# A paged-attention and adapter kernel: loops written out, row indices, page loads and gathers moved

**Profile.** The page is one execution under the profiler, slowest core; times in us unless marked ns, Lnnn a source line. Parts: engine busy times, 40 slices in busy tenths (PEclk is TensorE's granted clock), DMA queues, the critical chain, the costliest instruction groups (busy, mean ns, idle before and its releaser), DMA issues. The chain is left out here.

```text
span 1467.4 us, 32046 instructions
## 1 busy us (share of the span) xinstructions
PE 1410.2 (96%) x9304; PEld 1255.5 (86%) x9304; DVE 1029.0 (70%) x2344; ACT 911.0 (62%) x2166; POOL 833.8 (57%) x1127
## 2 busy tenths in 40 slices
PE   5999999999999999999999999989999989999999
PEld 3878888878999999999999999987888867877787
DVE  8989999708999999989999998966233223344324
ACT  5878888737888888878888887865224033232321
POOL 6646566547787787777878777727100055463500
PEclk8999999999999999999999999999999999999999
DMA  5222325287898889888888987948440053264311
GB/s 170 87 87 115 143 86 199 79 304 238 278 298 280 270 267 288 289 267 270 271 286 286 297 276 243 285 182 326 187 161 12 0 201 116 70 196 133 116 51 58
DMA packets 194528, 284.96 MB, mean 194 GB/s; under 512 B 17441, under 2 KB 153377, under 8 KB 188962
## 3 DMA queue, kind: packets, MB, share of 16 engines
q1 hardware_dynamic: 163490, 184.27, 38.4%
q0 software_dynamic: 30976, 99.90, 20.2%
HBM read 240.06 MB, written 44.04 MB: 194 GB/s over the span
## 5 line engine op out<-in xcount | busy, mean ns | idle before, releaser
L850 PE MATMUL ps<-probs_t,v_pages 128*128 128x128 f32 x2048 | 273.3, 277 | 4.8 <-DMA v_pages<-in_v_rows,v_rows_now 2.9
L901 ACT ACTIVATE probs<-probs,low 128x544 f32<-128x544 f32 x256 | 192.1, 750 | 112.2 <-DVE low L945 110.0
L850 PEld LDWEIGHTS ps<-probs_t,v_pages 128*128 128x128 f32 x2048 | 251.3, 193 | 8.8 <-DMA v_pages<-in_v_rows,v_rows_now 3.1
L938 DVE TENSOR_TENSOR k_lo<-k_pages,k_hi 128x576 fp32r<-128x576 f32 x256 | 198.5, 776 | 43.9 <-ACT k_hi L878 43.9
L121 PE MATMUL ps<-k_hi,q_lo 128*128 128x272 f32 x512 | 172.1, 336 | 16.2 <-DVE k_lo L938 7.8
L945 DVE CUSTOM_DVE_ANT_0 probs<-ps,mask 128x544 f32<-128x544 f32 x256 | 182.9, 714 | 0.0
L932 DVE TENSOR_SCALAR probs<-probs,inv 128x544 f32<-128x544 f32 x256 | 149.2, 583 | 38.4 <-PE ps L123 4.8
L878 ACT ACTIVATE k_hi<-k_pages 128x576 fp32r<-128x576 f32 x256 | 170.6, 667 | 4.8 <-DMA k_pages<-in_k_pages 3.9
L121 PE MATMUL ps<-w_qkv_hi,x_lo 128*128 128x512 f32 x384 | 160.3, 417 | 9.7 <-POOL w_qkv_lo L606 8.3
L223 POOL DMA_INDIRECT v_pages<-in_v_rows,v_rows_now x128 | 130.4, 1018 | 58.5 <-issue 31.6
L210 POOL DMA_INDIRECT k_pages<-in_k_pages,k_rows_now x128 | 130.4, 1019 | 55.2 <-issue 29.3
(11 more groups left out here) (158 smaller groups left out, 3260.6 us busy)
## 6 DMA issues: line engine op xcount, KB each, us to landing
k_pages<-in_k_pages SPq DMA_DIRECT2D x384, 128.0 KB
q_scratch<-k_pages SPq DMA_DIRECT2D x8, 2048.0 KB, 7.3
q<-q_scratch SPq DMA_DIRECT2D x32, 512.0 KB
o_scratch<-o_t SPq DMA_DIRECT2D x32, 512.0 KB
o_in<-o_scratch SPq DMA_DIRECT2D x16, 1024.0 KB, 8.8
w_qkv<-in_w_qkv SPq DMA_DIRECT2D x11, 1024.0 KB, 8.9
w_gu<-in_w_gu SPq DMA_DIRECT2D x22, 512.0 KB, 4.1
k_pages<-k_scratch SPq DMA_DIRECT2D x64, 128.0 KB
```

The costliest lines, as they stand in the source:

```text
L850: nc.tensor.matmul(dst, vg[n][:, c, h * D:h * D + D], pt[b][:, c, :], start=(c == 0), stop=False)
L901: nc.scalar.activation(p[:, :], p[:, :], ACT.Exp, bias=low[b][:, 0:1], scale=-1.0, accum_out=tot[b][:, :]).then_inc(exp_done, 1)
L938: nc.vector.tensor_tensor(k_lo[j % RING][:, :, :], kg[n][:, :, h, :], k_hi[j % RING][:, :, :], ALU.subtract)\
```

**Starting point.**

- time, median of 3: 1468.07 us (1467.19 to 1468.63)
- the profiled execution's own time: 1469.24 us
- its span in the profile: 1467.4 us
- instructions: 32046
- TensorE matmul (PE) busy: 1410.2 us, 96%
- TensorE weight load (PEld) busy: 1255.5 us, 86%
- VectorE (DVE) busy: 1029.0 us, 70%
- ScalarE (ACT) busy: 911.0 us, 62%
- GpSimd (POOL) busy: 833.8 us, 57%
- mean granted TensorE clock: 0.986 of full speed
- DMA: 284.96 MB, mean 194 GB/s

**Task.**

```python
x = x + attention(x, Wq, Wk, Wv, Wo, q_norm_w, k_norm_w, k_cache, v_cache, block_table, cache_seqlens)
x = x + gated_mlp(x, W_gate, W_up, W_down, A_*, B_*, lora_indices)
x = x + scattered_lora(x, A, B, adapter_ids)
x = x + labeler_linear(x, labeler_index, W, lora_A, lora_B_w)

def attention(x, ...):                         # x: (32, 32, 512) float32
    q = rope(rmsnorm(x @ Wq.T, q_norm_w), pos) # 32 query heads of 128
    k = rope(rmsnorm(x @ Wk.T, k_norm_w), pos) # 8 key heads of 128
    v = x @ Wv.T
    k_all = concat([k_cache[block_table].reshape(bsz, 512, HK, D), k], axis=1)
    v_all = concat([v_cache[block_table].reshape(bsz, 512, HK, D), v], axis=1)
    scores = where(valid, einsum('bqhd,bkhd->bhqk', q, k_all) / sqrt(128), -1e30)
    return einsum('bhqk,bkhd->bqhd', softmax(scores), v_all).reshape(bsz, seqlen, HQ * D) @ Wo.T

def gated_mlp(x, ...):                         # 1376 hidden, rank-16 adapters by sequence
    gate = x @ W_gate.T + 0.5 * (x @ A_gate[i].T) @ B_gate[i].T
    up   = x @ W_up.T   + 0.5 * (x @ A_up[i].T) @ B_up[i].T
    act = silu(gate) * up
    return act @ W_down.T + 0.5 * (act @ A_down[i].T) @ B_down[i].T

def scattered_lora(x, ...):  return (x @ B[adapter_ids].T) @ A[adapter_ids].T   # rank 16, one of 64 by sequence
def labeler_linear(x, ...):  return x @ W.T + 0.5 * (x @ lora_A[labeler]) @ lora_B_w.T   # rank 32
```

**Modification.** The loops over pairs in project_qkv and attend are written out, so each step's waits are on constants. The key tables are built in four parts among the steps of the second pair, and the row indices after the last pair. The first sequence's direct page loads are issued ahead of the stores of projected values, as soon as the ninth tile's store is done. The second sequence's value gather goes from the start of attend to the end of GpSimd's part of project_qkv; its buffer (v_pages1) now lives from the start and lends its space to sq, turned and normed. In the last pair of attend, the loads of the output weights wait for the last value gather. Three of the four b_gu gathers of the tail's first half are issued in project_out, into buffers w_out0 and o_in0, which now stay; the third gate weight tile of the first half is split ahead of the first activation.

```diff
...
@@ -170,6 +170,7 @@
         "k": [sb(f"k_pages{n}", [P, NPP + 2, HK, PSIZE]) for n in range(2)],
         "q": [sb(f"q_{n}", [P, HK, P]) for n in range(2)],
         "v0": sb("v_pages0", [P, KCH, HK * D]),
+        "v1": sb("v_pages1", [P, KCH, HK * D]),
         "vn": [sb(f"v_new{n}", [P, HK * D]) for n in range(2)],
         "pn": [sb(f"probs_new_t{n}", [P, P]) for n in range(2)],
...
@@ -244,7 +246,8 @@
         table = lambda n: kv["v0"][:, n, :].rearrange("p (t d) -> p t d", t=TILES)
         cos_w, sin_w = [table(0), table(1)], [table(2), table(3)]
-        sq = [sb(f"sq{n}", [P, BANK]) for n in range(2)]
+        part = lambda i: kv["v1"][:, i // 2, i % 2 * BANK:i % 2 * BANK + BANK]
+        normed, turned, sq = [part(n) for n in range(4)], [part(4 + n) for n in range(2)], [part(6 + n) for n in range(2)]
         ss = [sb(f"ss{n}", [P, HPT]) for n in range(2)]
...
@@ -291,13 +292,10 @@
         V_BANKS = (6, 7, 0, 1)
         ident = t["c"][:, C_ID:C_ID + P]
-        def pairs(eng, body, later=lambda: None):
-
-            body(0, True, 0)
-            later()
-            with eng.Fori(1, PAIRS_Q) as it:
-                body(it, False, 0)
-            body(PAIRS_Q, False, 1)
+        def pairs(eng, body):
+
+            for it in range(PAIRS):
+                body(it, it == 0, it // PAIRS_Q)
...
                 store(PAIRS * 2 - 2, 0)
-                LATE = 2
-                BY_STEP = 2
-                steps = -(-KLOAD // BY_STEP) + 1
+                sp.wait_ge(st_out[0], PAIRS * 16)
+                sp.wait_ge(tab_in, 16)
+                for j in range(KLOAD):
+                    load_page(sp, a, t, kv, 0, 0, j)
                 for n in range(2 * TILES):
                     tile, col = n % TILES, n // TILES * BANK
                     sp.wait_ge(v_copied, n + 1)
                     sp.dma_start(s["v"][tile * P:tile * P + P, col:col + BANK], v_st[n % 4]).then_inc(v_out[n % 4], 16)
                     if n == 1:
                         store(PAIRS * 2 - 1, 1)
-                    if n == LATE:
-                        for b in range(2):
-                            sp.wait_ge(st_out[b], PAIRS * 16)
-                        sp.wait_ge(tab_in, 16)
-
-                    b, i = (n - LATE) // steps, (n - LATE) % steps
-                    if n >= LATE and b < 1:
-                        if i == 0:
-                            load_new(sp, s, kv, b, b)
-                        for j in range((i - 1) * BY_STEP, min(i * BY_STEP, KLOAD)):
-                            if j >= 0:
-                                load_page(sp, a, t, kv, b, b, j)
-                assert steps + LATE <= 2 * TILES
+                    if n == 5:
+                        sp.wait_ge(st_out[1], PAIRS * 16)
+                        load_new(sp, s, kv, 0, 0)
             @block.tensor
...
-                    then(last)
-
-                tables(0, -SCALE)
+                def table_part(kind, f, i):
+                    h, sine = i // 2, i % 2
+                    wgt = normw[:, kind, (h ^ sine) * half:(h ^ sine) * half + half].unsqueeze(1)
+                    dst = (sin_w if sine else cos_w)[kind][:, :, h * half:h * half + half]
+                    return nc.vector.scalar_tensor_tensor(out=dst, in0=trig[:, 1 - sine, :, :], scalar=-f if sine and not h else f,
+                                                          in1=wgt.to_broadcast([P, TILES, half]), op0=ALU.mult, op1=ALU.mult)
+
+                for i in range(4):
+                    last = table_part(0, -SCALE, i)
+                then(last)
+                KEY_TABLES = {6: 0, 9: 1, 12: 2, 15: 3}
...
-
-                    tables(1, 1.0)
+                        if it == 1 and j in KEY_TABLES:
+                            last = table_part(1, 1.0, KEY_TABLES[j])
+                            if KEY_TABLES[j] == 3:
+                                then(last)
+
+                def rows():
                     nc.vector.scalar_tensor_tensor(
                         out=kv["iv"][:, :].rearrange("p (b c) -> p b c", b=BATCH), scalar=float(PSIZE),
                         in0=ints[:, I_TAB:I_KTAB].rearrange("p (b c) -> p b c", b=BATCH),
                         in1=con[:, C_VROW:C_ID].unsqueeze(1).to_broadcast([P, BATCH, KCH]), op0=ALU.mult, op1=ALU.add)
-                    nc.vector.tensor_scalar(kv["ik"][:, :], ints[:, I_KTAB:I_SEQT], float(D), col(C_PART), ALU.mult, ALU.add)
+                    nc.vector.tensor_scalar(kv["ik"][:, :], ints[:, I_KTAB:I_SEQT], float(D), col(C_PART), ALU.mult, ALU.add)\
+                      .then_inc(rows_done, 1)
                     nc.vector.tensor_scalar(t["i1"][:, :], ints[:, I_L1:I_LG], float(RANK), col(C_R16), ALU.mult, ALU.add)
...
                 for n in range(2):
                     nc.vector.memset(kv["vn"][n][:, :], 0.0)
                     nc.vector.memset(kv["pn"][n][:, :], 0.0)
@@ -629,21 +622,24 @@
                 for c in range(CH):
                     rest(PAIRS, 1, c)
-                pool.wait_ge(mul_done, QK_STEPS)
+                pool.wait_ge(rows_done, 1)
                 gather_values(nc, pool, a, t, kv, kv["v0"], 0, 0)
                 for n in range(2):
                     pool.wait_ge(st_out[n], PAIRS * 16)
                 for n in range(2):
                     gather_keys(nc, pool, a, t, kv, n, n)
-
-
-def out_weights(nc, sem, ctx):
-
-
-    sb = lambda name, shape, dt=F32: ctx.enter_context(nc.sbuf_tensor(name, shape, dt, side="right"))
+                pool.wait_ge(tr_done, QK_STEPS)
+                gather_values(nc, pool, a, t, kv, kv["v1"], 1, 1)
+
+
+def out_weights(nc, sem, kept, ctx):
+
+
+    sb = lambda name, shape, n: (ctx if n else kept).enter_context(nc.sbuf_tensor(f"{name}{n}", shape, F32, side="right"))
+    w0, o0 = sb("w_out", [P, REP, HID], 0), sb("o_in", [P, BATCH, REP, SEQ], 0)
     return {
-        "w": [sb(f"w_out{n}", [P, REP, HID]) for n in range(2)],
-        "o": [sb(f"o_in{n}", [P, BATCH, REP, SEQ]) for n in range(2)],
+        "w": [w0, sb("w_out", [P, REP, HID], 1)],
+        "o": [o0, sb("o_in", [P, BATCH, REP, SEQ], 1)],
         "o_st": [sem(f"o_st{n}") for n in range(2)],
         "w_in": [sem(f"w_out_in{n}") for n in range(2)],
...
@@ -715,11 +711,8 @@
         def pairs(eng, body, last=False):
-            body(0, True, False)
-            with eng.Fori(1, PAIRS - last) as it:
-                body(it, False, False)
-            if last:
-                body(PAIRS - 1, False, True)
+            for it in range(PAIRS):
+                body(it, it == 0, last and it == PAIRS - 1)
...
@@ -761,6 +754,7 @@
                             store(it - 1, n)
                     if last:
+                        sp.wait_ge(v_in[1], PAIRS * 16 * KCH)
                         for n in range(2):
                             load_out_w(sp, a, wo, n, n)
...
@@ -806,7 +800,6 @@
                 for j in range(Q_AHEAD):
                     split_q(0, j)
-                gather_values(nc, pool, a, t, kv, vg[1], 1, 1)
                 pairs(pool, body, last=True)
...
@@ -1023,6 +1016,10 @@
                 gather_table(nc, pool, a, tf, "a_gu")
                 gather_table(nc, pool, a, tf, "a_down")
+                pool.wait_ge(lo_done, (HK - 1) * PER_K)
+                for g in range(3):
+                    gather(nc, pool, a, tf, tf["b_gu"][g], "b_gu", I_NOW_G + g, tf["b_gu_in"])
+
             @block.tensor
             def _(pe):
...
+
+    from_o = wo["o"][0][:, :, :, :].rearrange("p b r s -> p (b r s)")
+    from_w = wo["w"][0][:, :, :].rearrange("p r e -> p (r e)")
+    assert 2 * FPAD + 2 * HID <= BATCH * REP * SEQ and FPAD + HID <= REP * HID
     return {
+        "b_gu": [from_o[:, 0:FPAD], from_o[:, FPAD:2 * FPAD], from_w[:, 0:FPAD]],
+        "b_dn": [from_o[:, 2 * FPAD + g * HID:2 * FPAD + g * HID + HID] for g in range(2)],
+        "a2_0": from_w[:, FPAD:FPAD + HID],
+        "b_gu_in": sem("b_gu_in"),
         "stage": [sb(f"stage{n}", [P, SEQ_H, width]) for n, width in enumerate(STAGE_W)],
...
@@ -1248,7 +1254,7 @@
         t_3 = sb("t_3", [P, GPH3, GTOK3])
         stage_in, w_in, arranged = tf["stage_in"], tf["w_in"], tf["arranged"]
-        b_gu_in, b_dn_in, a2_in, b3_in = sem("b_gu_in"), sem("b_dn_in"), sem("a2_in"), sem("b3_in")
+        b_gu_in, b_dn_in, a2_in, b3_in = tf["b_gu_in"], sem("b_dn_in"), sem("a2_in"), sem("b3_in")
         w_hi_done, w_lo_done, w_used = tf["w_hi_done"], tf["w_lo_done"], sem("w_gu_used")
         dn_in = [sem(f"w_dn_in{n}") for n in range(2)]
...
@@ -1337,7 +1343,7 @@
                         gather_table(nc, pool, a, tf, "a_down")
                         pool.wait_ge(gate_mm, h * FCH)
-                    for g in range(GPH2):
+                    for g in range(3 if first else 0, GPH2):
                         gather(nc, pool, a, tf, b_gu[g][:, :], "b_gu", I_NOW_G + g, b_gu_in)
...
@@ -1535,7 +1541,7 @@
                     for c in range(0 if not first else CH, CH):
```

(37 more changed lines are left out.)

**Outcome.** Faster: a run takes 1.1% less time than it did.

| | before | changed |
|---|---|---|
| time, median | 1468.35 us (1467.19 to 1469.75) | 1450.28 us (1449.3 to 1452.02) |
| span of the profiled execution | 1467.4 us | 1448.7 us |
| instructions executed | 32046 | 29398 |
| TensorE matmul busy | 1410.2 us | 1401.0 us |
| mean granted clock | 0.986 | 0.992 |

The medians differ by 18.1 us. The ratio of the two kernels is 0.9892, 95% interval 0.9873 to 0.9910, which is 15.9 us (13.2 to 18.6 us).

What follows compares the result with a forecast made beforehand. The prediction took TensorE to bound every stage, so only its gaps and the low clock after them could be won. Terms 4.5 + 6 + 4.5 + 7.5 + 1 = 23.5 us, less 2.5 us, gave 1447 us, range 1439 to 1457.

Steps and rivals of the forecast that it cites:

- 2.5 us held back: Taken off the sum for the fourth low-rank gather, which still comes late, and for transfers crowding the projected values' phase.
- The last gather: Last value gather no longer shares DMA engines with output weights: 2.9 us waiting and 1.7 us clock, say 4.5 us.
- the low-rank gathers: Gated MLP: three of four gathers come earlier, ending a 4.6 us wait; with clock and third weight split, 7.5 us.
- The loop: Attention loop written out loses its back edges: 13 or 14 waits of 0.43 us each, 6 us.
- The key tables: Tables and row indices leave the gap between first two query tile pairs, hidden in VectorE's slack over later steps: 4.5 us.
- the start of attend: Second sequence's value gather leaves GpSimd at attention's start, freeing its query splits: only 1 us counted.
- The opening claim of the prediction: TensorE bounds the kernel in every stage, busy 96% of the span.
- the weight split ahead: Gated MLP: the third weight split done ahead takes most of 2.0 us, inside the 7.5 us term.

**Why the prediction was right, and which of its terms were not.**

The prediction was 1447 us with a range of 1439 to 1457 us; the kernel took 1450.28 us instead of 1468.35 us. The direction was right and the sum was close, 21 us forecast (23.5 us of terms less 2.5 us held back) and 18.1 us measured between the medians, 15.9 us by the ratio. Its terms were less good than the sum. The last gather and the low-rank gathers came about by the mechanism named, near their size. The loop had the right size by another mechanism than the one named. The key tables were worth a quarter of their term, and the start of attend lost time instead of winning it; of the 5.5 us counted for these two, the traces have a lead of 0.7 us left when the second pair of sequences begins with its values. That the sum came out near is in part luck: 2.1 us of what the traces gained lie in one disturbed pair and 1.2 us in project_out, and neither was forecast.

**The main cause of the gain is the attention loop written out.** The prediction took the 16 waits with no cause shown, 6.9 us, as 13 or 14 back edges of 0.43 us each, 6 us. With the attention loop alone written out in the old kernel the time was 1461.33 us against 1466.98 us, ratio 0.9967 (0.9944 to 0.9989), and undisturbed pairs of sequences went from 40.04 us to 39.57 us: 0.47 us a pair, or 6.6 us if each of 14 gained it. With the loop put back alone into the changed kernel the time was 1461.24 us, ratio 0.9970 (0.9948 to 0.9991), against 0.9892 for the whole change; TensorE waited 12.2 us in 18 pieces of "issue", 0.68 us each, and attend took 9.2 us longer. Undoing it cost 11.0 us of the median, the most of any part (the low-rank gathers: 7.0 us), and alone it gave 5.7 us.

**But the waits are not at the back edge: they are waits for GpSimd.** GpSimd splits each head's queries into the two parts, q_hi and q_lo, that TensorE multiplies. A wait in the middle of a pair of the old kernel, and the same place in the changed one (start us, duration us):

```profile
395.40 0.94 POOL L210 DMA_INDIRECT k_pages<-in_k_pages,k_rows_now  x1 [0.30 <-issue]
...
396.36 0.30 POOL L785 CAST q_hi<-q 128x128 fp32r<-128x128 f32 x1
...
396.73 0.75 POOL L787 TENSOR_TENSOR q_lo<-q,q_hi 128x128 fp32r<-128x128 f32 x1
396.74 0.39 PE L851 MATMUL ps<-probs_new_t,v_new 128*128 128x128 f32 x2
...
397.59 0.37 PE L121 MATMUL ps<-k_hi,q_lo 128*128 128x272 f32 x1 [0.46 <-issue]
```

```profile
395.01 0.30 POOL L779 CAST q_hi<-q 128x128 fp32r<-128x128 f32 x1
...
395.39 0.76 POOL L781 TENSOR_TENSOR q_lo<-q,q_hi 128x128 fp32r<-128x128 f32 x1
...
395.78 0.39 PE L844 MATMUL ps<-probs_new_t,v_new 128*128 128x128 f32 x2
...
396.25 0.37 PE L121 MATMUL ps<-k_hi,q_lo 128*128 128x272 f32 x1
```

In all 16 "issue" waits of the old kernel, all 4 of the changed one and all 18 with the loop put back, TensorE's product starts 0.10 us after the q_lo that it needs is ready; the profile names no cause because it did not connect the two. TensorE's own back edges lie elsewhere:

```profile
L719 PEldq COMPARE_BRANCH  x14: 83/215/221, 417.5 to 945.1; - x14
```

The first branch, at 417.5 us, comes 19.9 us after the wait at 397.6 us, and around ten of the 14 branches no matmul starts more than 0.1 us late. The Trainium skill, Advanced Engine Details and Errata, Control Flow Timing, gives a compare-and-branch as about 108 ns; by that the 14 back edges would be worth 1.5 us, an estimate from the page's figure. The trace has the branch at 0.22 us in the median on TensorE and 0.05 us on GpSimd, and it decides: the cost that matters is not the branch.

GpSimd is on average 57% busy, but in a steady pair it has no time to spare. These are all its waits over four pairs of the old kernel, from 440 to 600 us (us in total, times, longest us); they are its pauses of 0.3 and 0.8 us ahead of each gather, and none is for TensorE:

```profile
POOL k_pages L210 <- issue: 7.3, 24, 0.3
POOL v_pages L223 <- issue: 7.0, 23, 0.3
POOL v_pages L223 <- POOL v_rows_now L218: 6.5, 8, 0.8
POOL k_pages L210 <- POOL k_rows_now L205: 6.5, 8, 0.8
POOL v_pages L223 <- DMA k_pages<-in_k_pages: 0.3, 1, 0.3
```

Its operations and these pauses, with 0.08 us inside each split, fill the pair: 31.8 and 8.3 us of 40.04 us in the old kernel, 31.4 and 8.2 us of 39.57 us in the changed one. So written-out code made GpSimd's part of a pair 0.47 us shorter, and TensorE, which needs its splits, followed. Under 0.1 us of that is a pause behind GpSimd's own branch (0.07 us, none in the changed kernel); the rest is that its gathers and splits ran 0.4 us shorter, and why they did is open. It also fits that straight-line code is not free of such waits: with the second sequence's gather put back at the start of attend they were 6.0 us in 9 pieces. The opening claim of the prediction, that TensorE bounds every stage, does not hold in attend.

**The last value gather ahead of the output weights: predicted 4.5 us, measured 3.8 us.** With the weights' loads let go first, TensorE waited 2.9 us for the values again, the 5 us behind had a clock of 0.77, and the last pair took 40.96 us instead of 37.12 us. The price of the wait was exact; the clock's price was a little too high.

**The low-rank gathers in the tail: predicted 7.5 us, measured 5.6 us.** With all four back in the tail the wait of 4.6 us returned and the tail took 292.8 us instead of 287.2 us, the whole of what it had gained (5.7 us). The fourth gather, still issued late, left no wait for b_gu, so nothing of the 2.5 us held back was needed for it. The term was made of 4.6 us of waiting, 1.7 us of clock and 1.2 us for the weight split ahead; the clock was worth 1.0 us and the split nothing that shows. That wait of 1.2 us only moved: in the changed kernel TensorE waits 1.8 us at its next step.

```profile
PE ps L121 <- DVE gated L1643: 1.8, 1, 1.8
```

**The key tables: predicted 4.5 us, worth 1.1 us.** Two things were wrong. First, the parts built among the steps are not hidden, although VectorE had slack: eight products there took 27.37 us instead of 25.44 us, 1.9 us lost. Two of the four parts fell beside a GpSimd subtraction and took 1.65 us instead of 0.66 us (engine by engine, the changed kernel's timeline: start us, duration us):

```profile
97.34 0.66 DVE L535 SCALAR_TENSOR_TENSOR v_pages<-trig,norm_w 128x512 f32<-128x512 f32 x1
...
106.69 1.30 POOL L599 TENSOR_TENSOR w_qkv_lo<-w_qkv,w_qkv_hi 128x512 fp32r<-128x512 f32 x1
106.79 0.18 DVE L568 RECIPROCAL inv_ms<-ms 128x4 f32<-128x4 f32 x1
106.88 1.65 DVE L535 SCALAR_TENSOR_TENSOR v_pages<-trig,norm_w 128x512 f32<-128x512 f32 x1
```

The operation that meets GpSimd's runs 1.0 us longer than the one that meets none, and ends 0.5 us after GpSimd's. The Trainium skill, GPSIMD Engine Reference, Specifications, says that GpSimd shares its SBUF interfaces with VectorE and contends with VectorE instructions that have two SBUF inputs; this operation has two, and the trace agrees. Second, 1.6 us of the wait's price was the low clock behind it, and that was chance: with the tables put back between the pairs, TensorE waited as long but kept the full clock, and the products took 28.49 us instead of the 30.07 us of the profiled old kernel. So project_qkv got only 1.1 us longer. The old kernel's own code took 28.52 us there too, in the execution with only its attention loop written out. The time with the tables put back, 1455.95 us, is 5.7 us above the changed kernel's; its trace puts the rest in stages that the edit doesn't touch, and this is not settled.

**The start of attend: predicted 1 us gained, 3.2 us lost in the gap.** The prediction saw only that a gather leaves GpSimd at the start of attend; it did not ask what that gather holds up where it went. GpSimd's wait at the start of attend, in the changed kernel:

```profile
POOL q_hi L779 <- POOLq L300: 8.6, 1, 8.6
```

Line 300 is the end of the block: GpSimd had issued its last gather at 317.6 us, and its drain lasted until 326.8 us, 1.1 us after that gather's last packet, though SyncE had issued its last store and drained by 324.0 us. In the old kernel it was the other way round: GpSimd had drained at 320.8 us, and the block ended behind the last store, issued at 327.1 us. TensorE, which had finished project_qkv 3.7 us earlier than before, started the scores only 0.4 us earlier, so the gain of the tables (and of that execution's earlier first tile) was lost at the block's end. With the gather put back into attend the gap fell from 6.6 to 3.4 us, but the first pair of sequences took 46.9 us instead of 43.9 us, and the time was 1451.7 us, as good as the same. The second path is the key pages of the second sequence. ScalarE's wait for them ended at 344.7 us with the gather put back and at 344.8 us in the changed kernel, though the scores had begun at 325.4 us in the one and at 328.7 us in the other. So moving the gather was worth about nothing, and a shorter gap alone would not have been worth its 3.2 us either. The same goes for about half of what the old kernel with only its loop written out lost in its first pair (46.9 us instead of 43.7 us): its scores began 2.4 us earlier, and the pages came 0.9 us earlier. The other 1.7 us there stay open.

**Not foreseen: 1.2 us in project_out,** whose first stretch had a clock of 0.83 instead of 0.66 after the same wait of 3.8 us. The same stage took 177.0 us in the run with only the tables put back and 175.8 us with only the gather put back, so it goes with the execution and not with the change.

On the clock: in the stretches above it fell behind idle time of TensorE, between its levels of 2.4 and 1.2 GHz. The Trainium skill, TensorE: Matmul & The Clock Gate, What's actually happening, says that the activity window is free-running, so that the point of the transition varies from run to run. The executions with the same 2.8 us of waiting at the tables, and 1.6 us of difference behind it, agree.

**What to carry to other kernels.**

A wait for which a profile names no cause is not a wait for nothing. Before pricing it, put its end beside the ends of the operations on the other engines that the waiting one needs, and beside the branches: here it ended 0.10 us after GpSimd's split each time and lay 20 us from the back edge. An engine at 57% on average can still set the pace of one stage; add up its operations and its fixed pauses over one iteration and compare that with the iteration. A block's end waits for all of GpSimd's outstanding gathers, not for their issue: before moving a gather ahead of one, look up when its last packet will land and who else fills the DMA engines then, and what the next stage waits for besides. Price a wait by its own microseconds; the low clock behind a short one may or may not come in the next execution.

**What the runs showed of the hardware that I had not expected.**

- GpSimd's drain at the end of project_qkv lasts until 1.0 to 1.3 us after the last packet of its gathers, in all eight kernels traced, 9.2 us after the last gather was issued in the changed one.
- GpSimd pauses 0.3 us between two gathers and 0.8 us ahead of the first of four; with 16 gathers these pauses are 6.9 of the 40.04 us of a pair of the old kernel.
- A VectorE operation of two SBUF inputs took 1.65 us instead of 0.66 us beside a GpSimd operation.
- Written out, the program moved 1.84 MB through the instruction queues instead of 0.79 MB, and the undisturbed pairs were none the longer for it, 39.57 us in straight-line code and 40.04 us in the loop:

```profile
q8 instruction: 74, 1.21, 0.3%
q14 instruction: 77, 0.63, 0.1%
```

- Two pairs of attend, near 620 us and 870 us of the span, take longer than the others in every kernel run here, loop or not: 43.7 and 43.8 us in the old kernel, 43.3 and 41.7 us in the changed one. In each of them GpSimd pauses 1.8 us before one gather in the old kernel, 2.0 us in the changed one, where 0.3 us is usual. Since GpSimd sets the pace there this is likely their cause; this was not pursued.
